# A graph network on one core: prefix sums first, scores in pieces, degree from relation columns, slot tables in a later stage

## What was changed

The two prefix matmuls of the opening stand ahead of the transposes of the weights. The scores are made in three pieces, two of them between the tiles of the loop. The degree is summed over the 34 relation columns of the counts, where it was summed over the 1,280 node columns. The tables of the pairs, their matmuls and the store of the slot table move from the counting stage into the second projection. GpSimd does nothing during the heads; it walks the slots in the second projection and the second attention, the first 32 weights there too, and the rest of the weights in the message stage, four after each pair of message gathers, in a loop that is written out. The sources are turned to integers in one copy on VectorE, so that GpSimd's copies go.

```diff
-W_HEADS, W_SECOND = 4, 9
+S_SECOND, W_SECOND, W_PAIRS = 5, 2, 4
...
+        rtab_i = rtab[:, :].bitcast(i32)
...
                     pe.wait_ge(s_const, 4)
+                    pe.wait_ge(s_tot, 1)
+                    nc.tensor.matmul(PS[:EP, 7, 0:NT], tri[:EP, :EP], tot[:EP, 0:NT], start=True, stop=True)
+                    nc.tensor.matmul(PS[:, 7, 64:64 + NT], ones[:EP, :], tot[:EP, 0:NT],
+                                     start=True, stop=True).then_inc(s_pref, 1)
                     pe.wait_ge(s_w1, 16)
...
-                    pe.wait_ge(s_tot, 1)
-                    nc.tensor.matmul(PS[:EP, 7, 0:NT], tri[:EP, :EP], tot[:EP, 0:NT], start=True, stop=True)
-                    nc.tensor.matmul(PS[:, 7, 64:64 + NT], ones[:EP, :], tot[:EP, 0:NT],
-                                     start=True, stop=True).then_inc(s_pref, 1)
...
-                    for j in range(NT):
-                        turn(j)
-                        place_columns(columns(j))
-                    pe.wait_ge(s_fold, 1)
-                    for n, (at, w) in enumerate(UV):
+                    def scores(n):
+                        at, w = UV[n]
...
+                    pe.wait_ge(s_fold, 1)
+                    for j in range(NT):
+                        turn(j)
+                        place_columns(columns(j))
+                        if j in (4, 8):
+                            scores(j // 4 - 1)
+                    scores(2)
+                    place_columns(TAIL[0:8])
                     pe.wait_ge(s_uvr, 3)
...
-                    place_columns(TAIL)
+                    place_columns(TAIL[8:])
...
-                        link(v.tensor_reduce(deg[:, :], C[:, :, 0:NP], AX.X, ALU.add))
+                        link(v.tensor_reduce(deg[:, :], C[:, :, NP:], AX.X, ALU.add))
...
-                @block.gpsimd
-                def _(pool):
-                    groups = pool.value_load(n_groups[0:1, 0:1], min_val=GROUPS_MIN, max_val=GROUPS)
-                    walk(pool, groups, range(WALKS), slot_table, slot_at, slot_of, s_sld)
-                    walk(pool, groups, range(W_HEADS), inv_count, weight_at, weight, s_wload)
-                    walk_done(pool, groups, s_sld)
...
-                    walk(pool, groups, range(W_HEADS, W_SECOND), inv_count, weight_at, weight, s_wload)
+                    pool.wait_ge(s_slots, 16)
+                    walk(pool, groups, range(S_SECOND), slot_table, slot_at, slot_of, s_sld)
...
+                        if j == 2:
+                            sp.wait_ge(s_tables, 1)
+                            sp.dma_start(slot_table.rearrange("(j p r) o -> p j (r o)", p=P, r=RELATIONS),
+                                         pairi[:, 0, :, :]).then_inc(s_slots, 16)
...
+                    nc.tensor.matmul(banks(7, NT * RELATIONS), tri[:, :], pflat, start=True, stop=True)
+                    nc.tensor.matmul(banks(6, NT * RELATIONS), ones[:, :], pflat, start=True, stop=True).then_inc(s_rpre, 1)
                     pe.wait_ge(s_w2, 16)
...
                     last.then_inc(s_wa2, 1)
+                    pe.wait_ge(s_rn, 1)
+                    for n in range(TABLE_COLS):
+                        last = nc.tensor.matmul(banks(6, TABLE_COLS * P)[0:1, n * P:(n + 1) * P], n_started[:, n:n + 1],
+                                                ident[:, :], start=True, stop=True)
+                    last.then_inc(s_trel, 1)
                     pe.wait_ge(s_w2e, 2 * KH + 1)
+                    pe.wait_ge(s_runs, 1)
...
-                    walk(pool, groups, range(W_SECOND, WALKS), inv_count, weight_at, weight, s_wload)
-                    walk_done(pool, groups, s_wload)
+                    walk(pool, groups, range(S_SECOND, WALKS), slot_table, slot_at, slot_of, s_sld)
+                    walk(pool, groups, range(W_SECOND), inv_count, weight_at, weight, s_wload)
+                    walk_done(pool, groups, s_sld)
...
+                    v.tensor_copy(rtab_i, rtab[:, :])
...
-                    def gather(t, n, u):
-                        pool.wait_ge(s_tn, n)
-                        nc.gpsimd.tensor_copy(gidx[:, u, :], rtab[:, ds(t, 1)]).then_inc(s_idx, 1)
-                        pool.wait_ge(s_idx, n - NT)
-                        pool.sem_inc(s_go, 1)
-                        pool.indirect_dma_start(gx[:, u, :], None, h_dram,
-                                                bass.IndirectOffsetOnAxis(gidx[:, u, :], 0)).then_inc(s_gx[u], 16)
+                    def gather(t):
+                        pool.wait_ge(s_tn, NT + 1 + t)
+                        pool.indirect_dma_start(gx[:, t % 2, :], None, h_dram,
+                                                bass.IndirectOffsetOnAxis(rtab_i[:, t:t + 1], 0)).then_inc(s_gx[t % 2], 16)
+
+                    def weights(t0):
+                        c = t0 // WALK
+                        with pool.If(groups > c * (WALK // GT)):
+                            if t0 % WALK == 0:
+                                pool.wait_ge(s_wload[c % 2], c // 2 * (16 * WALK))
+                            for t in range(t0, t0 + W_PAIRS):
+                                pool.indirect_dma_start(weight[:, t:t + 1], None, inv_count,
+                                                        bass.IndirectOffsetOnAxis(weight_at[:, t:t + 1], 0)).then_inc(s_wload[c % 2], 16)
...
+                    for i in range(TL // 2):
+                        with pool.If(tiles > i * 2):
+                            gather(i * 2 + 1)
+                            gather(i * 2 + 2)
+                        if at < DST_TILES:
+                            weights(at)
+                            at += W_PAIRS
+                    walk_done(pool, groups, s_wload)
```

More of the change, by code:

```diff
@@ L157, in all_moved @@
             sp.wait_ge(s_moved, 16 * moves[0])
+        s_sld = [sem(f"slots_gathered{u}") for u in range(2)]
         s_wload = [sem(f"weights_gathered{u}") for u in range(2)]
@@ L399, in move, with score_rows @@
                                        banks(2 * (j % 2), KD * P)).then_inc(s_m0, 1)
+                    def score_rows(n):
+                        at, w = UV[n]
+                        act.wait_ge(s_uvd, n + 1)
+                        nc.scalar.copy(uvT[:, at:at + w], PS[:2 * HEADS, 6 + n % 2, 0:w]).then_inc(s_uvr, 1)
                     act.wait_ge(s_ones, 1)
@@ L423, in _ @@
                         move(j)
-                    for n, (at, w) in enumerate(UV):
-                        act.wait_ge(s_uvd, n + 1)
-                        nc.scalar.copy(uvT[:, at:at + w], PS[:2 * HEADS, 6 + n % 2, 0:w]).then_inc(s_uvr, 1)
+                        if j in (5, 9):
+                            score_rows(j // 4 - 1)
+                    score_rows(2)
                     act.wait_ge(s_uvt, 1)
@@ L603, in _ @@
                     last.then_inc(s_uvt, 1)
-                    place_columns(TAIL)
+                    place_columns(TAIL[8:])
+        present = holder(counts_life)("present", [P, NT, RELATIONS])
         with ExitStack() as st:
@@ L620, in gnn_kernel @@
                 zero16 = sb2("zero16", [P, NT * RELATIONS], bf16)
[L621 to L632, removed]
                 s_counts = sem("counts_done")
@@ L635, in gnn_kernel @@
                     "zeros_ready", "distances", "dst_hot_ready", "hot_ready", "hot_used", "group_added"))
[L636 to L640, removed]
+                s_inv, s_cT, s_cTe, s_deg = (sem(n) for n in (
+                    "inverse_counts", "ct_turned", "ct_moved", "deg_ready"))
+                s_pc = sem("pairs_counted")
                 with nc.Block() as block:
@@ L644, in _ @@
                     def _(sp):
-                        sp.wait_ge(s_tables, 1)
+                        sp.wait_ge(s_inv, 1)
                         sp.dma_start(inv_count.rearrange("(j p r) o -> p j (r o)", p=P, r=RELATIONS), inv[:, :, :]).then_inc(s_moved, 16)
-                        sp.wait_ge(s_tables, 2)
-                        sp.dma_start(slot_table.rearrange("(j p r) o -> p j (r o)", p=P, r=RELATIONS), pairi[:, 0, :, :]).then_inc(s_moved, 16)
-                        all_moved(sp, 2)
+                        all_moved(sp, 1)
                     @block.scalar
@@ L717, in _ @@
                         v.tensor_scalar(present[:, :, :].rearrange("p j r -> p (j r)"), banks(6, NT * RELATIONS), 0.0, None,
-                                        ALU.is_gt).then_inc(s_pres, 1)
+                                        ALU.is_gt)
                         link(v.tensor_scalar(inv[:, :, :], C[:, :, NP:], 1.0, None, ALU.max))
-                        v.reciprocal(inv[:, :, :], inv[:, :, :]).then_inc(s_tables, 1)
-                        link(v.tensor_reduce(deg[:, :], C[:, :, 0:NP], AX.X, ALU.add))
+                        v.reciprocal(inv[:, :, :], inv[:, :, :]).then_inc(s_inv, 1)
@@ L755, in _ @@
-                        link(last)
-                        v.tensor_reduce(n_started[:, :], started[:, :, :], AX.X, ALU.add).then_inc(s_rn, 1)
```

(101 more changed lines are left out.)

## The computation

```python
def gat_layer(x, W, att_src, att_dst, bias, src, dst, heads, out_ch):
    h = (x @ W.T).reshape(n, heads, out_ch)
    e = leaky_relu(einsum(h, att_src)[src] + einsum(h, att_dst)[dst], 0.2)
    ex = exp(e - segment_max(e, dst)[dst])
    alpha = ex / (segment_sum(ex, dst)[dst] + 1e-16)
    return segment_sum(alpha * h[src], dst) + bias

def graph_encoder(x, src, dst, edge_type, W_rel, W_root, b_rgcn, W_gcn, b_gcn):
    seg = edge_type * n + dst
    mean = segment_sum(x[src], seg) / maximum(segment_sum(1, seg), 1)
    h1 = einsum('rni,rio->no', mean, W_rel) + x @ W_root + b_rgcn
    xw, dinv = h1 @ W_gcn, rsqrt(segment_sum(1, dst) + 1)
    out = segment_sum(xw[src] * dinv[src] * dinv[dst], dst) + xw * dinv ** 2
    return out + b_gcn

h = relu(layernorm(x)); x = x + gat_layer(relu(gat_layer(h, ...)), ...)
h = relu(layernorm(x)); x = x + graph_encoder(h, ...)
```

## Where the time went without the edit

| | us |
|---|---|
| median of three runs (2583.8 to 2585.01) | 2584.22 |
| the profiled execution, its own time | 2581.27 |
| its span in the profile | 2579.5 |

### Profiler output for the unedited kernel

One profiled execution on the slowest core, in us unless ns is written; L12 is line 12 of the kernel. 1 busy time (PEld: TensorE's weight loads), 2 busy tenths in 40 slices (PEclk: granted clock), 3 DMA queues, 4 the chain that ended last, 5 costly groups with the idle time before them and its releaser, 6 DMA issues. The chain is left out here.

```text
span 2579.5 us, 46806 instructions
## 1 busy us (share of the span) xinstructions
PE 2297.4 (89%) x14035; PEld 1810.5 (70%) x14080; DVE 1452.0 (56%) x2097; ACT 753.5 (29%) x1007; POOL 798.2 (31%) x823
## 2 busy tenths in 40 slices
PE   5989799488869928969999999999999997999999
PEld 3666544377756615558888888888888885555878
DVE  7899999899954755233544444444444442343322
ACT  3267420477741131121222322322322220000210
POOL 0000058777637350001222222222222225776000
PEclk8999899799988969989999999999999998999999
DMA  3000011122121056243465555555555547887022
GB/s 113 2 1 0 3 44 41 42 62 61 61 86 42 26 199 268 117 171 115 178 219 195 183 212 203 183 203 211 183 194 217 187 146 280 306 291 278 1 66 77
DMA packets 135073, 352.60 MB, mean 137 GB/s; under 512 B 26765, under 2 KB 50290, under 8 KB 134888
## 3 DMA queue, kind: packets, MB, share of 16 engines
q1 hardware_dynamic: 78264, 171.13, 18.7%
q0 software_dynamic: 37168, 127.24, 14.8%
q10 hardware_dynamic: 19584, 53.49, 5.2%
HBM read 257.02 MB, written 94.77 MB: 136 GB/s over the span
## 5 line engine op out<-in xcount | busy, mean ns | idle before, releaser
L1501 PE MATMUL PS<-whi,ghi 128*128 (+1 forms) x1752 | 463.1, 345 | 0.0
L1501 PE MATMUL PS<-whi,glo 128*128 (+1 forms) x1752 | 451.4, 339 | 0.0
L1501 PE MATMUL PS<-wlo,ghi 128*128 (+1 forms) x1752 | 448.7, 337 | 0.0
L1385 ACT CAST ghi<-PS 128x768 fp32r<-128x768 f32 x147 | 117.8, 801 | 744.8 <-issue 351.8
L168 POOL DMA_INDIRECT slot_of<-slot_table,slot_at x176 | 210.5, 1196 | 391.0 <-issue 391.0
L1501 PEld LDWEIGHTS PS<-wlo,ghi 128*128 128x128 f32 x1752 | 268.1, 188 | 39.6
L1501 PEld LDWEIGHTS PS<-whi,glo 128*128 128x128 f32 x1752 | 267.2, 188 | 38.3
L1501 PEld LDWEIGHTS PS<-whi,ghi 128*128 128x128 f32 x1752 | 268.2, 189 | 32.6
L1431 DVE TENSOR_TENSOR glo<-PS,ghi 128x768 fp32r<-128x768 f32 x147 | 140.8, 958 | 247.9 <-ACT ghi L1385 247.9
L1444 DVE COPY region_h<-PS 128x768 f32<-128x768 f32 x136 | 130.0, 956 | 243.8 <-PE PS L1501 243.8
L1007 PE MATMUL PS<-region_h,region_x 128*128 x1600 | 207.5, 290 | 63.8 <-DVE region_x L971 63.8
(11 more groups left out here) (279 smaller groups left out, 3162.7 us busy)
## 6 DMA issues: line engine op xcount, KB each, us to landing
wraw<-in_L_gnn_W_rel_dram SPq DMA_DIRECT2D x34, 2304.0 KB
msg_dram<-region_h ACTq DMA_DIRECT2D x136, 384.0 KB, 2.4
msg_dram<-CT SPq DMA_DIRECT2D x54, 384.0 KB, 3.7
region_h<-uv_rows SPq DMA_DIRECT2D x18, 640.0 KB, 4.5
ct_dram<-CT SPq DMA_DIRECT2D x1, 6400.0 KB
region_h<-ct_dram SPq DMA_DIRECT2D x10, 640.0 KB, 4.8
region_p<-m_rows SPq DMA_DIRECT2D x8, 640.0 KB, 6.9
h_dram<-region_p SPq DMA_DIRECT2D x8, 640.0 KB, 4.3
```

The costliest lines, as they stand in the source:

```text
L1501: last = nc.tensor.matmul(banks(2 + 2 * u, DIM)[:, a:a + w], g[:, u, k, :], w_[:, slot, k, a:a + w].rearrange("p o n -> p (o n)"), start=( ...
```

## Measured

Run time went down by 1.1%.

The changed kernel takes 2557.31 us (median of 4 runs, 2556.61 to 2557.75) against 2584.61 us of the kernel before (4 runs, 2583.8 to 2587.16): 27.3 us less, ratio 0.9892, 95% interval 0.9878 to 0.9907. A stage here begins with its first work: VectorE's blanking of a row for the counting, the first load for the later ones.

What follows compares the result with a forecast made beforehand. VectorE was taken to set the opening's pace, and TensorE to stand idle 0.0 us before its products in the message stage. The terms 10.8 + 8.5 + 17 - 3 = 33 us off 2584.2 gave 2551 us, range 2543 to 2564.

Steps and rivals of the forecast that it cites:

- the two large terms of the gain: Opening, prefix sums made earlier: 10.8 us off; end of the counting stage, degree and tables: about 17 us off.
- the scores in three pieces: Opening: VectorE's column ring stands 9.6 us while TensorE makes the scores in one piece; three pieces take about 8.5 us off.
- GpSimd's walk over the slots: Second projection: 80 gathers from about 794 us, at 1.16 us and 0.3 us of issue, end near 912 us, inside the stage.
- Prefix sums first: Opening: VectorE stands 11.09 us before the prefix sums; with the two small matmuls ahead of the transposes, 10.8 us off.
- End of the counting stage: Degree from 340 columns starts ScalarE's copies 12.9 us earlier, and the tables leave VectorE: about 17 us off.
- Second projection: VectorE's 9 us table chain hides under the weight load, but TensorE waits for its last part: 3 us back.
- Second attention and message stage: 128 gathers end before the second attention does; weight gathers take 6 of GpSimd's 14 us per tile pair, message gathers in time.
- The feared 1.5 us for each of 36 pairs: Message stage: queued weight gathers make each message gather 1.5 us late, 54 us, ending at 2605 us; chance of slower 0.05.

## Afterwards

### Why the prediction was right or wrong

The kernel got 27.3 us faster by the medians (2584.61 to 2557.31 us). The forecast was 33 us less, 2551 us, in a range from 2543 to 2564 us. The direction held, and so did the two large terms of the gain. Two steps failed: the scores in three pieces gave about a quarter of what was forecast, and GpSimd's walk over the slots was taken to end inside its stage at no cost. By the stages of the two traces the gain is 24.7 us; the scores gave 6.4 us less than forecast, and the second projection cost 3.1 us more.

The main cause is that two waits were taken off the path ahead of the heads. VectorE stood idle 11.09 us for prefix sums that TensorE made only after it had transposed the weights; with the two small matmuls first it waits 0.23 us. And at the end of the counting stage ScalarE's ten copies of the turned counts, and VectorE's own tables, stood behind a degree that VectorE summed over 12,800 numbers in 13.43 us; over the 340 relation columns the same degree takes 0.45 us. With the prefix sums alone put back the kernel took 2572.1 us, and its counting stage began 13.35 us later; with the degree alone put back it took 2573.32 us, and its heads began 13.66 us later. The profile has 30.05 us won by the start of the heads.

- **Prefix sums first, forecast 10.8 us: right.** VectorE's first use of them moved from 23.58 to 12.72 us, 10.86 us, and the engine carried that to the end of the opening. With the two matmuls put back behind the transposes it cost 13.35 us in the traced run, as the weights' load, behind which the sums then stand, ended later there.
- **Scores in three pieces, forecast 8.5 us: wrong.** The step took VectorE's 9.6 us of waits for TensorE, on the ring of twelve column buffers between them, for something that the ring would hide if the scores came in smaller pieces. With the scores in one piece again the counting stage began only 2.11 us later. TensorE is as good as full there: in the kernel before it was busy 65.19 us of the 67 from 71 to 138 us. Its own pace shows in the loop after a piece of the scores, where it is behind and waits for nothing. Timeline of TensorE, kernel after:

```profile
70.11 0.82 PE L554 MATMUL PS<-ident,CT 128*128 128x128 f32 x6
...
74.06 0.82 PE L554 MATMUL PS<-ident,CT 128*128 128x128 f32 x6
...
82.06 5.32 PE L599 MATMUL PS<-region_x,region_p 128*16 128x512 f32 x12
87.31 0.88 PE L554 MATMUL PS<-ident,CT 128*128 128x128 f32 x6
...
90.84 0.82 PE L554 MATMUL PS<-ident,CT 128*128 128x128 f32 x6
...
94.31 0.82 PE L554 MATMUL PS<-ident,CT 128*128 128x128 f32 x6
```

  A tile takes 3.95 us at VectorE's pace (70.11 to 74.06) and 3.47 at TensorE's (90.84 to 94.31). TensorE so regains 0.48 us a tile, while one piece of the scores costs it 5.25 us (82.06 to 87.31). The five tiles that follow a piece took 3.47 to 3.62 us each and regain 2.1 us together, which is what the opening gained beyond the prefix sums. Here splitting the work of a full engine moves the waits and does not remove them. With five sixths of the scores' products left out the ring's waits went and the counting stage began 7.62 us earlier: the amount of work was what counted.
- **End of the counting stage, forecast 17 us: right in kind, and close by some luck.** The stage shrank by 17.09 us in the trace. With the degree put back over the node columns, and the tables still moved away, it took 192.29 us: 13.71 us more than the changed kernel's 178.58, and 3.38 us less than the 195.67 before, which is the part of the tables. But in four runs in which this stage was left as in the changed kernel it took 176.22 to 176.63 us, so that its gain was 19.0 to 19.5 us there, and the degree's part 15.7 to 16.1. TensorE's low clock fell into a worse place in the changed kernel's trace, as the last section shows. That the 17 was met to a tenth is luck; by the four runs the term was two microseconds too small. The Trainium skill, "VectorE: DVE Perf Modes", section "The perf-mode tier table (the rule you actually need)", lists the reduction at the basic rate alone, whatever its data type and memory. The trace has nothing against it: 12,800 elements in 13.43 us are 1.05 ns each, and 340, which would be 0.36 us at that rate, took 0.45 us.
- **Second projection, forecast 3 us lost: one step right, the next one failed.** VectorE's last part of the tables held TensorE up, as forecast: its first turned tile began 3.33 us after TensorE had folded the attention vectors into the weights, where it was 0.26 us. As that folding ended 0.90 us sooner after the stage's first load, the tile came 39.87 us after that load, where it was 37.70: 2.17 us. The step that failed is that the walk of 80 slot gathers would end "just inside the stage" and so cost nothing. It took 120.47 us, where about 118 were forecast, and its last gather ended 1.9 us before the stage's last store; but the next stage began 6.84 us after that gather, 4.94 us behind the store, against 1.67 in the kernel before: 3.27 us lost. With the slot table stored earlier GpSimd was done 34 us ahead of the store, the gap was 1.68 us again, and the stage took 170.69 us, 2.44 more than before. The whole loss is 6.09 us: 2.17 and 3.27, and 0.65 in between. In four other runs with this projection unchanged the slot table was stored 2.4 to 2.7 us later in the stage, GpSimd ended it again, and the loss was 8.1 to 10.6 us.
- **Second attention and message stage, forecast no loss: right.** The 128 gathers ended at 1063.2 us, some 20 us before that stage did. Four weight gathers per pair of tiles left the message stage at 1038.87 us (1039.89 before), with TensorE's idle time before its products at 0.0 us. The feared 1.5 us for each of 36 pairs did not come.

The time behind the last gather is not the data's way alone. The Trainium skill, "Perfetto Trace Analysis", section "DMA Instruction — SWDGE (GPSIMD)", says that such a record ends when the descriptors have been generated and not when the data has moved. That would not give 6.84 us here: in the trace the packets of that queue end about 1 us after the last record. What GpSimd does in the rest of the time was not measured, and the cause of it stays open.

### What to carry to other kernels

A wait for another engine is only removed if that engine has time to spare: before splitting work to hide it, read the pace of the engine that would take it up, from a stretch in which it is behind. Before a barrier count every engine's end, also the one that only issues gathers, and leave room behind its last record, here 7 us. Sums over a wide array that a narrow one also holds are worth looking for where something else waits for them.

### What the runs showed of the hardware

From the end of GpSimd's last gather to the first load of the next stage it was 6.84 to 6.85 us in all five traces where GpSimd ended the second projection (the changed kernel and four of the runs); in the one where it was done early, the barrier cost 1.68 us behind the store.

TensorE's clock moved one stage by two microseconds between runs of the same code. The counting stage is the same in the changed kernel and in the runs with the slot table stored early, with the scores in one piece, with a sixth of their products, and with the prefix sums put back. It took 178.58 us in the first and 176.22 to 176.63 us in the other four. At its end TensorE turns the counts, 20 transposes ahead of ScalarE's copies and then as the copies free room. Timeline there, kernel after:

```profile
291.21 2.40 PE L761 MATMUL PS<-ident,region_h 128*128 128x128 f32 x20
...
296.44 5.03 PE L761 MATMUL PS<-ident,region_h 128*128 128x128 f32 x30 [2.83 <-ACT CT L675]
...
298.87 1.23 ACT L675 COPY CT<-PS 128x1280 f32<-128x1280 f32 x1 [1.35 <-PE PS L761]
```

and the run with the slot table stored early:

```profile
290.60 3.81 PE L761 MATMUL PS<-ident,region_h 128*128 128x128 f32 x20
...
295.83 2.44 PE L761 MATMUL PS<-ident,region_h 128*128 128x128 f32 x20 [1.42 <-ACT CT L675]
```

In both TensorE had stood idle for 2.19 us a little earlier. With the early store the granted clock then fell to 0.50, the lower of its two levels, 1.2 GHz; the first 20 transposes took 3.81 us, for which nothing waited, and the next ran at 1.00, 2.4 GHz. In the kernel after the first 20 ran at 1.00 in 2.40 us, TensorE so stood idle for longer, 2.83 us, and the next ran at 0.50; ScalarE had to wait 1.35 us for them. Busy time by window of these next transposes (length, then PE, PEld, DVE, ACT, POOL busy with counts, granted clock, DMA share, GB/s), kernel after:

```profile
296.40:298.90 2.50, 2.46 (x12) 2.46 (x13) 2.50 (x5) 1.15 (x2) 0.00 (x0) 0.50 0.06 10
```

and the run with the early store:

```profile
295.80:298.30 2.50, 2.44 (x20) 2.16 (x20) 2.50 (x5) 2.22 (x2) 0.00 (x0) 1.00 0.06 9
```

12 matmuls against 20 in the same 2.5 us. The Trainium skill, "TensorE: Matmul & The Clock Gate", section "What's actually happening", has the clock set by how busy the array has lately been. Both falls stand behind idle time, which agrees with it; why the same 2.19 us brought a fall in one run and none in the other was not measured.

The change did not open this idle time: in the kernel before TensorE was idle for 12.19 us at the same place, and ScalarE waited 1.36 us for it. A difference of two microseconds in a stage of one trace is the change's only when other runs with the same code show it too.
